# Operand loads in one queue, unused products first, other loads held back: an adapter and 4-bit feed-forward kernel

## The chip, the cores and the metric

The kernel runs on the 8 cores of one Trainium2 chip. Each core computes 512 of the 4096 tokens and none talks to another. The metric is the device time in microseconds of the slowest core, so what seven cores gain counts for nothing if the eighth does not. Each core has five engines with instruction streams of their own: TensorE (PE) multiplies, VectorE (DVE), ScalarE (ACT) and GpSimd (POOL) work elementwise, SyncE (SP) issues transfers. They wait for each other by semaphores.

## The reference

Two stages and a residual, for x of 128 batches by 32 tokens by 512 features:

```
base = x @ W.T + b                            # 512 -> 512
y    = base + ((x @ A[slot]) @ B[slot]) * 2   # rank-16 adapter, one of 32 slots per batch
w_gu = scale[group] * (nibble - (zero + 1))   # 4-bit weights, 512 -> 2 * 1376
h    = silu(y @ w_gate) * (y @ w_up)
out  = x + h @ w_down                         # 4-bit weights, 1376 -> 512
```

All of it is float32 to the caller.

## The kernel before

Features lie on the partitions, tokens (512 of them, the widest product) on the free axis. The 512 features are KT = 4 quarters of 128 rows, the 1376 inner features FT = 11 tiles (the last of 96).

To multiply at the fast rate and still be exact enough, an operand is split in two values of a rounded type: x_hi is x rounded, x_lo is x minus x_hi, and so for the weights of the first stage, wc_hi and wc_lo. A rounding is one elementwise instruction over a 128x512 quarter, a remainder is a second. The first stage then is three products for each quarter k and each of four output blocks: wc_hi by x_hi, wc_hi by x_lo (`cond_high`), wc_lo by x_hi (`cond_low`); four quarters make 48 products at line 831.

PE's list at the beginning is `cond_high(0)`, `cond_low(0)`, `cond_high(1)`, `cond_low(1)`, `cond_high(2)`, the eight transposes of the gathered adapter rows (line 845), `cond_high(3)`, `cond_low(2)`, a small product that counts irregular groups (860), x by the adapters (864, eight products that the trace records as two each), `cond_low(3)`, and `adapters_up` (873), which add the adapter's second half to the first stage. Then come the gate and up products (895, 898) and the down products (912, 920) of the eleven tiles, in an order written out by hand. Nothing plans at run time but semaphores: each engine works through its list in order.

The queues at the beginning: SP issues x quarter 0, the small tables `ints` and `columns`, x quarters 1 to 3, then packed zeros and weights of the second stage, and waits for the adapters' gathered rows (`b_loaded`) before the rest. ACT's own queue issues the adapter indices, the four quarters of the first stage's weights (`wc_in`) with the identity between them, then loads its function table, runs one warm-up Silu (line 416), and rounds wc quarter 0, then x and wc quarters 1 to 3 in turn. DVE rounds x quarter 0, makes the row numbers of the adapters, and then all remainders; between them `check_groups` and `invert_scales`, later `count_odd`. POOL gathers the adapter rows by indirect transfers (two for `a_rows`, two for `b_in`) and then makes `ratios` and `squares`, which `count_odd` waits for. DVE goes on with the zeros (`prepare_gate_up_zeros`), the first weights (`sum_gate_up`), and masks the adapters' ranks (`ranks_masked`, line 651), which `adapters_up` waits for.

`gate` is a buffer of the second stage with nothing in it at the beginning. LN, 256, is half of a core's tokens.

Of the kernel before, what the change touches and what calls it, by code (L numbers as in the profile page):

```python
# [13 lines left out]
ACT = mybir.ActivationFunctionType  # L14
# [3 lines left out]
P = 128  # L18
D = 512
KT = D // P  # L20
# [8 lines left out]
LN = LB * T  # L29
# [67 lines left out]
def adaln_ffn(nc, xT, adapter_ints, ints, wcT, columns, lora_a, lora_b, q_gu, z_gu, z_gu_rows, q_d, q_d_tail, z_d, z_d_rows,  # L97
              identity,
              s_gu_rows, s_d_rows, outT):
    with ExitStack() as ctx:  # L100
# [3 lines left out]
        def sem(name):  # L104
            return ctx.enter_context(nc.semaphore(name))
# [74 lines left out]
        q_gu_loaded = [sem(f"q_gu_loaded{i}") for i in range(3)]  # L180
        q_d_loaded = [sem(f"q_d_loaded{i}") for i in range(3)]

        warm_step, dve_step = sem("warm_step"), sem("dve_step")
        rows_made, odd_made, odd_filled, odd_taken = (sem("rows_made"), sem("odd_made"), sem("odd_filled"),
                                                      sem("odd_taken"))
        inverse_made, ratios_made, squares_made = sem("inverse_made"), sem("ratios_made"), sem("squares_made")
        x_hi_made, x_lo_made, wc_hi_made = sem("x_hi_made"), sem("x_lo_made"), sem("wc_hi_made")
        wc_lo_made, first_x_hi_made = sem("wc_lo_made"), sem("first_x_hi_made")
        a_turned, a_made = sem("a_turned"), sem("a_made")
        ranks_filled, ranks_made = sem("ranks_filled"), sem("ranks_made")  # L190
        cond_filled, y_hi_made, y_lo_made = sem("cond_filled"), sem("y_hi_made"), sem("y_lo_made")
# [28 lines left out]

        def gu_made_of(m):
            return (first_gu_made, m + 1) if m < PREPARED else (gu_made, m + 1 - PREPARED)

        def x_hi_of(k):
            return (x_hi_made, k) if k else (first_x_hi_made, 1)

        def gu_bank(m, half):
            return m % 2 * 2 + half
# [25 lines left out]
        @block.sync  # L254
        def _(sp):
            def load_q_gu(i, tiles):
                words = slice(gu_words(tiles.start).start, gu_words(tiles.stop - 1).stop)
                for part in range(2):
                    sp.dma_start(q_gu_sb[part * P // 2:(part + 1) * P // 2, words], q_gu[:, words]
                                 ).then_inc(q_gu_loaded[i], 16)  # L260

            def load_z_gu(i):
                words = zeros_words(ZEROS_OF[i])
                sp.dma_start(zw_gu[:, words], z_gu[:, words]).then_inc(z_gu_loaded[i], 16)

            def load_z_d(i):
                tiles = DOWN_ZEROS_OF[i]
                words = slice(tiles.start * D_WORDS, tiles.stop * D_WORDS)
                sp.dma_start(zw_d[:, tiles.start:tiles.stop, :].rearrange("p g w -> p (g w)"), z_d[:, words]
                             ).then_inc(z_d_loaded[i], 16)  # L270

            def load_q_d(i, tiles):
                words = slice(tiles.start * D // 4, tiles.stop * D // 4)
                for part in range(2):
                    rows = slice(part * P // 2, (part + 1) * P // 2)
                    sp.dma_start(q_d_sb[rows, tiles.start:tiles.stop, :].rearrange("p m n -> p (m n)"), q_d[:, words]
                                 ).then_inc(q_d_loaded[i], 16)

            def load_q_d_tail():
                n = width(FT - 1) // 2  # L280
                for part in range(2):
                    sp.dma_start(q_d_sb[part * n:(part + 1) * n, FT - 1, :], q_d_tail).then_inc(q_d_loaded[2], 16)

            for k in range(KT):
                sp.dma_start(x_in[:, k, :], xT[k * P:(k + 1) * P, :]).then_inc(x_loaded[k], 16)  # L285
                if k == 0:
                    sp.dma_start(ints_sb[:], ints).then_inc(ints_loaded, 16)  # L287
                    sp.dma_start(columns_sb[:], columns).then_inc(columns_loaded, 16)  # L288
            load_z_gu(0)
            load_q_gu(0, range(0, EARLY))  # L290
            load_z_d(0)
            load_z_gu(1)
            sp.wait_ge(b_loaded, 16 * LG)
            load_q_d(0, range(0, EARLY))
            load_q_gu(1, range(EARLY, 2 * EARLY))
            load_q_d(1, range(EARLY, FT - 1))
            load_z_d(1)
            load_z_gu(2)
            load_z_gu(3)
            load_z_d(2)  # L300
            load_z_gu(4)
            load_q_gu(2, range(2 * EARLY, FT))
            load_q_d_tail()
            for i, (j, tokens) in enumerate(OUT_PARTS):
                sp.wait_ge(out_made, i + 1)
                sp.dma_start(outT[j * P:(j + 1) * P, tokens], x_in[:, j, tokens]).then_inc(out_stored, 16)
            sp.wait_ge(out_stored, 16 * len(OUT_PARTS))

        @block.gpsimd
        def _(pool):  # L310
            pool.memset(warm[:], 0.0).then_inc(warm_step, 1)

            def gather(out, table, rows_of, loaded):
                pool.indirect_dma_start(out, None, table, bass.IndirectOffsetOnAxis(ap=rows_of, axis=0)
# [32 lines left out]
            pool.wait_ge(rows_made, 1)  # L347
            for g in range(LG):
                gather(a_rows[:, g, :], lora_a, rows[:, g:g + 1], a_loaded[g])
            for g in range(LG):  # L350
                gather(b_in[:, g, :], lora_b, rows[:, g:g + 1], b_loaded)
            make_ratios()
# [55 lines left out]
        @block.scalar  # L408
        def _(act):
            act.dma_start(adapter_ints_sb[:], adapter_ints).then_inc(adapter_ints_loaded, 16)  # L410
            for k in range(KT):
                if k == 2:
                    act.dma_start(ident[:], identity).then_inc(ident_loaded, 16)
                act.dma_start(wc_in[:, k, :], wcT[k * P:(k + 1) * P, :]).then_inc(wc_loaded[k], 16)
            act.wait_ge(warm_step, 1)
            act.activation(warm[:], warm[:], ACT.Silu).then_inc(warm_step, 1)

            def x_high(k):
                act.wait_ge(x_loaded[k], 16)
                act.activation(x_hi[:, k, :], x_in[:, k, :], ACT.Copy).then_inc(x_hi_made, 1)  # L420

            def w_high(k):
                act.wait_ge(wc_loaded[k], 16)
# [3 lines left out]
                act.wait_ge(a_turned, g + 1)  # L427
                act.activation(a_sb[:, g, :], gu_ps[:, g, :], ACT.Copy).then_inc(a_made, 1)

            w_high(0)  # L430
            for k in range(1, KT):
                x_high(k)
                w_high(k)
            def first_weights(m):
                act.wait_ge(gu_summed, m + 1)
# [90 lines left out]
        def _(dve):  # L526
# [5 lines left out]
                instruction.then_inc(dve_step, 1)  # L532
                dve.wait_ge(dve_step, steps[0])

            def first_x_high():
                dve.wait_ge(x_loaded[0], 16)
                dve.tensor_copy(x_hi[:, 0, :], x_in[:, 0, :]).then_inc(first_x_hi_made, 1)

            def x_low(k):
                dve.wait_ge(*x_hi_of(k))  # L540
                dve.tensor_tensor(x_lo[:, k, :], x_in[:, k, :], x_hi[:, k, :].bitcast(F32),  # L541
                                  ALU.subtract).then_inc(x_lo_made, 1)

# [109 lines left out]
                                  rank_mask.unsqueeze(2).to_broadcast([P, LB, T]), ALU.mult  # L653
                                  ).then_inc(ranks_made, 1)

            first_x_high()
            adapter_rows()
            for k in range(3):
                x_low(k)
                if k == 2:  # L660
                    check_groups()
                    invert_scales()
                w_low(k)
            x_low(3)
            count_odd()
            w_low(3)
# [152 lines left out]
        def _(pe):  # L819
# [12 lines left out]
                              start=(k == 0 and w is wc_hi and v is x_hi), stop=False)  # L832

            def cond_high(k):
                cond_part(k, wc_hi, x_hi, (wc_hi_made, k + 1), x_hi_of(k))
                cond_part(k, wc_hi, x_lo, (wc_hi_made, k + 1), (x_lo_made, k + 1))

            def cond_low(k):
                cond_part(k, wc_lo, x_hi, (wc_lo_made, k + 1), x_hi_of(k))

            def turn_adapters(g):
                pe.wait_ge(a_loaded[g], 16)
                for k in range(KT):
                    part = slice(k * P, (k + 1) * P)
                    mm = pe.transpose(gu_ps[:, g, part], a_rows[:, g, part], ident[:])  # L845
                mm.then_inc(a_turned, 1)

            cond_high(0)
            cond_low(0)
# [239 lines left out]
```

## Time and profile before

| what | value |
|---|---|
| median of 3 runs | 96.33 us (96.09 to 96.51) |
| the profiled execution | 96.4 us |
| its span, slowest core | 94.2 us (92.8 to 94.2 over the cores) |
| PE busy | 84.3 us, 89% of the span |
| first product of PE, core 5 | 5.77 us |
| DMA | 7.60 MB in all |

The span is the time from the first to the last instruction of a core; some 2 us of the measured time lie around it. The profile shows the slowest core, here core 5, and every other one can be asked for. Matmuls overlap in the records, so the time that one takes is read from the distance between the starts of two, or from the chain of waits.

### The profile page before, as it was taken

The page shows a single profiled execution, that of the slowest core. Times are in us where ns is not written, and L with a number is a line of the kernel's source. Part 1 is how long each engine was busy: PE and PEld are TensorE (multiplying, and loading weights), DVE is VectorE, ACT ScalarE, POOL GpSimd, SP SyncE. Part 2 cuts the span into 40 slices and gives each one's busy share as a digit, 9 for nine tenths or more (in the row PEclk, how much of TensorE's full clock was granted, in tenths as well). Part 3 has the DMA queues.
Part 4 walks back from the last instruction along what each step waited for, and adds up shares of the span by engine and source line. Part 5 has one row for each costly group of instructions (what it writes and reads, how often), then busy time and mean ns, then how long its engine had stood idle before and what let it go on. Part 6 is the DMA issues. An engine that isn't in the chain of part 4 may idle for free.

```text
span 94.2 us, 1224 instructions; the slowest of 8 cores (92.8 to 94.2 us)
## 1 busy us (share of the span) xinstructions
PE 84.3 (89%) x354; PEld 65.7 (70%) x354; DVE 72.3 (77%) x147; ACT 62.6 (66%) x98; POOL 40.5 (43%) x51
## 2 busy tenths in 40 slices
PE   0059899999999999999999999999999999999930
PEld 0047587878888778788786787878778887768810
DVE  0440497767669897999899998999999777799670
ACT  0440725527587888879879697987978778688200
POOL 1087106000000219876937478484765808248000
PEclk9999999999999999999999999999999999999995
DMA  1899999629799200000000000000000000000084
GB/s 32 241 182 279 302 302 268 204 60 159 202 221 244 59 0 0 0 0 0 0 3 0 7 0 0 0 0 0 0 0 0 3 0 7 0 0 3 0 303 142
DMA packets 4855, 7.60 MB, mean 81 GB/s; under 512 B 1040, under 2 KB 2544, under 8 KB 4848
## 3 DMA queue, kind: packets, MB, share of 16 engines
q1 hardware_dynamic: 3664, 5.35, 22.6%
q10 hardware_dynamic: 864, 1.12, 4.5%
q0 software_dynamic: 320, 1.05, 3.5%
q8 instruction: 3, 0.05, 0.2%
q14 instruction: 4, 0.03, 0.1%
HBM read 6.46 MB, written 1.05 MB: 80 GB/s over the span
## 4 chain that ended last, share of the span: by engine, by line
PE 84%; DMA 8%; SPq 1%; ACT 1%; DVEq 1%; issue 1%; DVE 0%
PE psum L895 23%; PE psum L898 22%; PE psum L920 11%; PE psum L912 11%; PE psum L831 9%; DMA x_in<-xT 8%; PE psum L864 4%; PE psum L873 4%; PE psum L845 1%; DVEq L100 1%; ACT x_hi L420 1%; ACT wc_hi L424 1%; SPq L288 0%; SPq L287 0%; SPq L285 0%
## 5 line engine op out<-in xcount | busy, mean ns | idle before, releaser
L895 PE MATMUL psum<-y_hi,gu_w 128*128 128x512 f32 (+1 forms) x88 | 35.8, 407 | 0.0
L898 PE MATMUL psum<-y_lo,gu_w 128*128 128x512 f32 (+1 forms) x88 | 34.8, 395 | 0.0
L691 DVE TENSOR_SCALAR psum<-psum,ratios 128x512 f32<-128x512 f32 (+1 forms) x31 | 22.9, 756 | 3.0 <-PE psum L898 2.7
L455 ACT ACTIVATE psum<-psum,ratios 128x512 f32<-128x512 f32 (+1 forms) x33 | 21.4, 667 | 3.7 <-PE psum L898 3.6
L474 ACT ACTIVATE psum<-psum,ratios 128x512 f32<-128x512 f32 x34 | 20.5, 661 | 2.5 <-PE psum L920 2.5
L895 PEld LDWEIGHTS psum<-y_hi,gu_w 128*128 128x128 f32 (+1 forms) x88 | 16.3, 186 | 6.5 <-ACT psum L455 1.2
L898 PEld LDWEIGHTS psum<-y_lo,gu_w 128*128 128x128 f32 (+1 forms) x88 | 16.4, 186 | 3.5
L344 POOL TENSOR_SCALAR d_w<-d_sum 128x512 fp32r<-128x512 uint8 (+1 forms) x11 | 6.9, 630 | 24.0 <-DVE d_sum L645 23.8
L920 PE MATMUL psum<-x_lo,d_w 128*128 128x512 f32 (+1 forms) x44 | 17.2, 395 | 0.0
L912 PE MATMUL psum<-x_hi,d_w 128*128 128x512 f32 (+1 forms) x44 | 17.2, 395 | 0.0
L366 POOL TENSOR_TENSOR x_lo<-h_in,x_hi 128x512 fp32r<-128x512 f32 x10 | 12.9, 1294 | 0.8
L336 POOL TENSOR_SCALAR gu_w<-gu_sum 128x1024 fp32r<-128x1024 uint8 (+1 forms) x8 | 8.2, 1021 | 7.9 <-DVE gu_sum L637 7.7
L831 PE MATMUL psum<-x_hi,wc_hi 128*128 128x512 f32 x16 | 5.5, 473 | 6.1 <-ACT wc_hi L424 6.1
L920 PEld LDWEIGHTS psum<-x_lo,d_w 128*128 128x128 f32 (+1 forms) x44 | 8.3, 189 | 2.0
L912 PEld LDWEIGHTS psum<-x_hi,d_w 128*128 128x128 f32 (+1 forms) x44 | 8.3, 188 | 2.0
L700 DVE SCALAR_TENSOR_TENSOR h_in<-psum,columns_sb,gate 128x512 f32<-128x512 f32 (+1 forms) x11 | 8.2, 747 | 1.6 <-ACT gate L469 1.5
L469 ACT ACTIVATE gate<-psum,columns_sb 128x512 f32<-128x512 f32 (+1 forms) x11 | 7.6, 688 | 2.7 <-PE psum L898 2.7
L831 PEld LDWEIGHTS psum<-x_hi,wc_hi 128*128 128x128 f32 x16 | 3.3, 221 | 7.0 <-ACT wc_hi L424 6.5
L360 POOL TENSOR_SCALAR x_hi<-h_in 128x512 fp32r<-128x512 f32 x10 | 6.4, 642 | 3.9 <-DVE h_in L700 3.2
L541 DVE TENSOR_TENSOR x_lo<-x_in,x_hi 128x512 fp32r<-128x512 f32 x4 | 2.8, 688 | 4.5 <-issue 4.2
L420 ACT ACTIVATE x_hi<-x_in 128x512 fp32r<-128x512 f32 x3 | 1.9, 632 | 6.1 <-DMA x_in<-xT 6.1
L436 ACT ACTIVATE gu_w<-gu_sum,columns_sb 128x1024 fp32r<-128x1024 uint8 x3 | 3.3, 1145 | 3.3 <-DVE gu_sum L637 3.3
(59 smaller groups left out, 91.9 us busy)
## 6 DMA issues: line engine op xcount, KB each, us to landing
x_in<-xT SPq DMA_DIRECT2D x4, 256.0 KB, 2.7
wc_in<-wcT ACTq DMA_DIRECT2D x4, 256.0 KB, 7.8
q_gu_sb<-q_gu SPq DMA_DIRECT2D x4, 192.0 KB, 8.7
outT<-x_in SPq DMA_DIRECT2D x3, 256.0 KB, 2.4
q_gu_sb<-q_gu SPq DMA_DIRECT2D x2, 304.0 KB, 6.4
q_d_sb<-q_d SPq DMA_DIRECT2D x2, 224.0 KB, 5.5
zw_gu<-z_gu SPq DMA_DIRECT2D x1, 256.0 KB, 13.8
outT<-x_in SPq DMA_DIRECT2D x2, 128.0 KB, 2.5
```

Source lines behind the costliest of these rows:

```text
L336: pool.tensor_scalar(gu_w[:, m % GU_SLOTS, 0:n], gu_sum[:, m % SUM_SLOTS, 0:n // 2].bitcast(U8), 1.0, BIAS, ALU.mult, ALU.add).then_inc(gu ...
L366: pool.tensor_tensor(h_lo[0:n, m % H_SLOTS], h_in[0:n, m % 2], h_hi[0:n, m % H_SLOTS].bitcast(F32), ALU.subtract).then_inc(h_lo_made, 1)
L455: act.activation(gu_ps[0:n, bank, :], gu_ps[0:n, bank, :], ACT.Copy, scale=r_gu[0:n, m, 0, g:g + 1]).then_inc(gu_passed[bank], 1)
L469: act.activation(gate[0:n, m % 2], gu_ps[0:n, bank, :], ACT.Silu, scale=s_gu[0:n, m, 0, GU_GROUPS - 1:GU_GROUPS]).then_inc(gu_passed[bank], 1)
L474: act.activation(down_ps[:, j, :], down_ps[:, j, :], ACT.Copy, scale=r_d[:, j, m:m + 1]).then_inc(down_passed[j], 1)
L691: dve.tensor_scalar(gu_ps[0:n, bank, :], gu_ps[0:n, bank, :], r_gu[0:n, m, 1, g:g + 1], None, ALU.mult).then_inc(gu_passed[bank], 1)
L700: dve.scalar_tensor_tensor(h_in[0:n, m % 2], gu_ps[0:n, bank, :], s_gu[0:n, m, 1, GU_GROUPS - 1:GU_GROUPS], gate[0:n, m % 2], ALU.mult, AL ...
L831: pe.matmul(down_ps[:, j, :], w[:, k, j * P:(j + 1) * P], v[:, k, :], start=(k == 0 and w is wc_hi and v is x_hi), stop=False)
L895: pe.matmul(out, w, y_hi[:, g, :], start=(g == 0), stop=False, skip_group_check=(g > 0))
L898: pe.matmul(out, w, y_lo[:, g, :], start=False, stop=True, skip_group_check=(g > 0)).then_inc(gu_filled[bank], 1)
L912: pe.matmul(down_ps[:, j, :], down_weight(m, j), h_hi[0:width(m), m % H_SLOTS], start=(m == 0), stop=False, skip_group_check=(m > 0))
L920: pe.matmul(down_ps[:, j, :], down_weight(m, j), h_lo[0:width(m), m % H_SLOTS], start=False, stop=True, skip_group_check=(m > 0)).then_inc ...
```

## The change

SP issues the quarters of x and of the first stage's weights in turn, x first, and then waits for the last of both before it issues anything else. ACT issues only the adapter indices at once; `ints`, `columns` and `identity` follow when x quarter 0 has landed, ahead of the table load in ACT's list. POOL fills 256 columns of `gate` with ones, and PE multiplies them five times into a bank that is overwritten later, before its first useful product. POOL waits for the last quarters of x and wc between the gathers of `a_rows` and those of `b_in`. DVE rounds all four quarters of x, ACT only the weights.

```diff
--- before.py
+++ after.py
@@ -180,12 +180,12 @@
         q_gu_loaded = [sem(f"q_gu_loaded{i}") for i in range(3)]
         q_d_loaded = [sem(f"q_d_loaded{i}") for i in range(3)]
 
-        warm_step, dve_step = sem("warm_step"), sem("dve_step")
+        warm_step, dve_step, gate_set = sem("warm_step"), sem("dve_step"), sem("gate_set")
         rows_made, odd_made, odd_filled, odd_taken = (sem("rows_made"), sem("odd_made"), sem("odd_filled"),
                                                       sem("odd_taken"))
         inverse_made, ratios_made, squares_made = sem("inverse_made"), sem("ratios_made"), sem("squares_made")
         x_hi_made, x_lo_made, wc_hi_made = sem("x_hi_made"), sem("x_lo_made"), sem("wc_hi_made")
-        wc_lo_made, first_x_hi_made = sem("wc_lo_made"), sem("first_x_hi_made")
+        wc_lo_made = sem("wc_lo_made")
         a_turned, a_made = sem("a_turned"), sem("a_made")
         ranks_filled, ranks_made = sem("ranks_filled"), sem("ranks_made")
         cond_filled, y_hi_made, y_lo_made = sem("cond_filled"), sem("y_hi_made"), sem("y_lo_made")
@@ -221,9 +221,6 @@
         def gu_made_of(m):
             return (first_gu_made, m + 1) if m < PREPARED else (gu_made, m + 1 - PREPARED)
 
-        def x_hi_of(k):
-            return (x_hi_made, k) if k else (first_x_hi_made, 1)
-
         def gu_bank(m, half):
             return m % 2 * 2 + half
 
@@ -283,9 +280,9 @@
 
             for k in range(KT):
                 sp.dma_start(x_in[:, k, :], xT[k * P:(k + 1) * P, :]).then_inc(x_loaded[k], 16)
-                if k == 0:
-                    sp.dma_start(ints_sb[:], ints).then_inc(ints_loaded, 16)
-                    sp.dma_start(columns_sb[:], columns).then_inc(columns_loaded, 16)
+                sp.dma_start(wc_in[:, k, :], wcT[k * P:(k + 1) * P, :]).then_inc(wc_loaded[k], 16)
+            sp.wait_ge(x_loaded[KT - 1], 16)
+            sp.wait_ge(wc_loaded[KT - 1], 16)
             load_z_gu(0)
             load_q_gu(0, range(0, EARLY))
             load_z_d(0)
@@ -309,6 +306,7 @@
         @block.gpsimd
         def _(pool):
             pool.memset(warm[:], 0.0).then_inc(warm_step, 1)
+            pool.memset(gate[:, 0, 0:LN], 1.0).then_inc(gate_set, 1)
 
             def gather(out, table, rows_of, loaded):
                 pool.indirect_dma_start(out, None, table, bass.IndirectOffsetOnAxis(ap=rows_of, axis=0)
@@ -347,6 +345,8 @@
             pool.wait_ge(rows_made, 1)
             for g in range(LG):
                 gather(a_rows[:, g, :], lora_a, rows[:, g:g + 1], a_loaded[g])
+            pool.wait_ge(x_loaded[KT - 1], 16)
+            pool.wait_ge(wc_loaded[KT - 1], 16)
             for g in range(LG):
                 gather(b_in[:, g, :], lora_b, rows[:, g:g + 1], b_loaded)
             make_ratios()
@@ -408,16 +408,12 @@
         @block.scalar
         def _(act):
             act.dma_start(adapter_ints_sb[:], adapter_ints).then_inc(adapter_ints_loaded, 16)
-            for k in range(KT):
-                if k == 2:
-                    act.dma_start(ident[:], identity).then_inc(ident_loaded, 16)
-                act.dma_start(wc_in[:, k, :], wcT[k * P:(k + 1) * P, :]).then_inc(wc_loaded[k], 16)
+            act.wait_ge(x_loaded[0], 16)
+            act.dma_start(ints_sb[:], ints).then_inc(ints_loaded, 16)
+            act.dma_start(columns_sb[:], columns).then_inc(columns_loaded, 16)
+            act.dma_start(ident[:], identity).then_inc(ident_loaded, 16)
             act.wait_ge(warm_step, 1)
             act.activation(warm[:], warm[:], ACT.Silu).then_inc(warm_step, 1)
-
-            def x_high(k):
-                act.wait_ge(x_loaded[k], 16)
-                act.activation(x_hi[:, k, :], x_in[:, k, :], ACT.Copy).then_inc(x_hi_made, 1)
 
             def w_high(k):
                 act.wait_ge(wc_loaded[k], 16)
@@ -427,9 +423,7 @@
                 act.wait_ge(a_turned, g + 1)
                 act.activation(a_sb[:, g, :], gu_ps[:, g, :], ACT.Copy).then_inc(a_made, 1)
 
-            w_high(0)
-            for k in range(1, KT):
-                x_high(k)
+            for k in range(KT):
                 w_high(k)
             def first_weights(m):
                 act.wait_ge(gu_summed, m + 1)
@@ -532,12 +526,12 @@
                 instruction.then_inc(dve_step, 1)
                 dve.wait_ge(dve_step, steps[0])
 
-            def first_x_high():
-                dve.wait_ge(x_loaded[0], 16)
-                dve.tensor_copy(x_hi[:, 0, :], x_in[:, 0, :]).then_inc(first_x_hi_made, 1)
+            def x_high(k):
+                dve.wait_ge(x_loaded[k], 16)
+                dve.tensor_copy(x_hi[:, k, :], x_in[:, k, :]).then_inc(x_hi_made, 1)
 
             def x_low(k):
-                dve.wait_ge(*x_hi_of(k))
+                dve.wait_ge(x_hi_made, k + 1)
                 dve.tensor_tensor(x_lo[:, k, :], x_in[:, k, :], x_hi[:, k, :].bitcast(F32),
                                   ALU.subtract).then_inc(x_lo_made, 1)
 
@@ -653,14 +647,17 @@
                                   rank_mask.unsqueeze(2).to_broadcast([P, LB, T]), ALU.mult
                                   ).then_inc(ranks_made, 1)
 
-            first_x_high()
+            x_high(0)
             adapter_rows()
             for k in range(3):
+                if k >= 1:
+                    x_high(k)
                 x_low(k)
                 if k == 2:
                     check_groups()
                     invert_scales()
                 w_low(k)
+            x_high(3)
             x_low(3)
             count_odd()
             w_low(3)
@@ -832,11 +829,11 @@
                               start=(k == 0 and w is wc_hi and v is x_hi), stop=False)
 
             def cond_high(k):
-                cond_part(k, wc_hi, x_hi, (wc_hi_made, k + 1), x_hi_of(k))
+                cond_part(k, wc_hi, x_hi, (wc_hi_made, k + 1), (x_hi_made, k + 1))
                 cond_part(k, wc_hi, x_lo, (wc_hi_made, k + 1), (x_lo_made, k + 1))
 
             def cond_low(k):
-                cond_part(k, wc_lo, x_hi, (wc_lo_made, k + 1), x_hi_of(k))
+                cond_part(k, wc_lo, x_hi, (wc_lo_made, k + 1), (x_hi_made, k + 1))
 
             def turn_adapters(g):
                 pe.wait_ge(a_loaded[g], 16)
@@ -844,6 +841,10 @@
                     part = slice(k * P, (k + 1) * P)
                     mm = pe.transpose(gu_ps[:, g, part], a_rows[:, g, part], ident[:])
                 mm.then_inc(a_turned, 1)
+
+            pe.wait_ge(gate_set, 1)
+            for _ in range(5):
+                pe.matmul(gu_ps[:, 0, 0:LN], gate[:, 0, 0:P], gate[:, 0, 0:LN], start=True, stop=True)
 
             cond_high(0)
             cond_low(0)
```

## Rows read from the trace of the kernel before

**Rows 1.** The page: busy time of each engine.

```profile
PE 84.3 (89%) x354; PEld 65.7 (70%) x354; DVE 72.3 (77%) x147; ACT 62.6 (66%) x98; POOL 40.5 (43%) x51
```

**Rows 2.** Chain of waits, core 5: start us, us, what.

```profile
2.11 7.88 DMA x_in<-xT
...
17.11 2.76 PE psum L831 x12
...
19.99 3.65 PE psum L864 x16
...
24.57 2.59 PE psum L873 x12
```

**Rows 3.** Waits of PE until 30 us: us in total, times, longest.

```profile
PE psum L831 <- ACT wc_hi L424: 6.1, 2, 5.8
```

**Rows 4.** Timeline, core 5: start us, us, engine, line, operation.

```profile
2.61 0.93 ACTq L414 DMA_DIRECT2D wc_in<-wcT  x2
3.45 0.43 DVE L537 CAST x_hi<-x_in 128x512 fp32r<-128x512 f32 x1 [3.45 <-DMA x_in<-xT]
3.57 1.28 ACT L416 ACT_TABLE_LOAD   x1 [3.57 <-issue]
5.77 1.35 PEld L831 LDWEIGHTS psum<-x_hi,wc_hi 128*128 128x128 f32 x4 [5.77 <-ACT wc_hi L424]
7.22 1.61 PEld L831 LDWEIGHTS psum<-x_lo,wc_hi 128*128 128x128 f32 x4
8.93 1.54 PEld L831 LDWEIGHTS psum<-x_hi,wc_lo 128*128 128x128 f32 x4
14.07 1.07 PE L831 MATMUL psum<-x_hi,wc_hi 128*128 128x512 f32 x4
```

**Rows 5.** Timelines of core 6 (first two lines) and of core 4.

```profile
6.09 1.35 PEld L831 LDWEIGHTS psum<-x_hi,wc_hi 128*128 128x128 f32 x4 [6.09 <-ACT wc_hi L424]
9.24 0.95 PEld L831 LDWEIGHTS psum<-x_hi,wc_lo 128*128 128x128 f32 x4
...
3.97 0.43 DVE L537 CAST x_hi<-x_in 128x512 fp32r<-128x512 f32 x1 [3.97 <-DMA x_in<-xT]
6.07 1.35 PEld L831 LDWEIGHTS psum<-x_hi,wc_hi 128*128 128x128 f32 x4 [6.07 <-ACT wc_hi L424]
11.07 1.32 PEld L831 LDWEIGHTS psum<-x_hi,wc_hi 128*128 128x128 f32 x4 [0.24 <-issue]
14.49 1.07 PE L831 MATMUL psum<-x_hi,wc_hi 128*128 128x512 f32 x4
```

**Rows 6.** Windows, core 5: busy by engine, clock, DMA share, GB/s.

```profile
0.00:6.00 6.00, 0.23 (x1) 0.23 (x2) 1.85 (x7) 2.12 (x3) 1.46 (x6) 1.00 0.60 138
6.00:12.00 6.00, 5.68 (x15) 4.17 (x16) 1.77 (x4) 1.90 (x4) 2.99 (x4) 1.00 0.98 278
```

**Rows 7.** Timeline, core 5: the warm-up memset on POOL.

```profile
0.74 0.10 POOL L311 MEMSET warm<- 128x1 f32 x1 [0.29 <-POOLq L1080]
```

**Rows 8.** Timeline, core 5: POOL, DVE and SP's queue.

```profile
8.86 0.95 POOL L314 DMA_INDIRECT b_in<-lora_b,rows  x1 [0.27 <-issue]
...
12.49 0.17 DVE L561 SCALAR_TENSOR_TENSOR group_wrap<-ints_sb 128x15 f32<-128x15 int32 x1
...
14.23 0.61 POOL L322 TENSOR_TENSOR ratios<-columns_sb,inverse 128x66 f32<-128x66 f32 x1 [4.43 <-DVE inverse L571]
...
15.90 0.22 DVE L575 TENSOR_SCALAR in_range<-squares 128x102 f32<-128x102 f32 x1 [0.25 <-POOL squares L328]
...
19.26 1.09 SPq L276 DMA_DIRECT2D q_d_sb<-q_d  x2
19.62 0.35 DVE L621 TENSOR_SCALAR q_gu_sb<-q_gu_sb,ints_sb 128x256 uint32<-128x256 uint32 x1 [1.36 <-DMA q_gu_sb<-q_gu]
...
23.68 0.42 DVE L651 TENSOR_TENSOR ranks<-psum,columns_sb 128x256 f32<-128x256 f32 x1 [0.51 <-PE psum L864]
```

**Rows 9.** Windows, core 1 (PE alone), after PE's last product.

```profile
91.50:92.00 0.50, 0.00 (x0) 1.00 0.82 279
```

## What the change will do to the time

> **What bounds the kernel now.** I read the page first [rows 1]: TensorE (PE) is busy 84.3 of 94.2 us. The chain of waits in order of time [rows 2] says where the rest is: it is the transfer of an x quarter until 9.99 (2.11 and 7.88), two roundings of ScalarE (ACT), and from 11.2 on PE alone, line after line, without a piece of waiting. The list of waits of PE has one entry for the first 30 us [rows 3]: 6.1 us for wc_hi, 5.8 of them before its first product. So whatever moves PE's work at the beginning moves the end by as much, and nothing behind 25 us is touched by this change except by loads that come later.
>
> The other loss is pace. The timeline of core 5 [rows 4] shows the first three groups of four weight loads starting at 5.77, 7.22 and 8.93: 1.71 us for four, 0.427 us a product, 512 columns at 1.2 GHz. The chain's 12 products from 17.11 take 2.76, 0.230 each, the 2.4 GHz level [rows 2] (the granted clock is printed as 1.00 all along, so the spacing has to be read). When the pace doubles differs by core although PE works without a gap [rows 5]: on core 6 in the group of 9.24, which takes 0.95, so about 3.3 us after its start at 6.09; on core 4, started at 6.07, the group of 11.07 still takes 1.32, against 0.9 for a fast one, and what follows is fast, so about 6.1 us after. Read this way, from the same two kinds of row, cores 0, 6 and 7 change after 3.3 to 3.5 us, cores 1, 3 and 5 after 4.6 to 4.9, cores 2 and 4 after 5.9 and 6.1.
>
> **The change, part by part.** *ACT's start.* Now its DMA issues end at 3.54, the table load, the warm Silu and the rounding of wc quarter 0 follow, and PE starts at 5.77: 2.20 us from the table load to PE [rows 4]. After the change ACT first waits for x quarter 0 (3.45 on core 5, 3.97 on core 4 [rows 4, 5]) and only then issues three DMAs, 0.48 each with what lies between (two take 0.93 at 2.61), 1.44 us; the table load is queued behind them. 3.45 + 1.44 + 2.20 = 7.09: PE's first useful product is 1.3 us later than now. x quarter 0 may land a little sooner with nothing beside it, at most by the 0.4 us that one issue takes; core 4 is 0.5 later. I take 7.1, with 6.7 and 7.6 as the ends. The weight quarter is no bound: at the 278 GB/s of [rows 6] it lands 0.95 us behind x, long before ACT has finished the table load.
>
> *x and weights in one queue.* Now x quarter 1 lands at 9.99 and PE, done with its first 12 products, waits for it. SP's queue then has 8 quarters of 256 KB, 2.10 MB, beside 0.17 MB of small loads and 0.52 MB of two gathers, 2.79 MB up to the last quarter. The windows [rows 6] move 0.83 MB by 6 us and 2.50 by 12, the rest at 278 GB/s takes 1.0: all has landed at T = 13.0. The quarters come evenly, so quarter 1 of both by about 7.5, quarter 2 by about 11. PE started at 7.1 needs quarter 1 at 9.9 at the earliest, quarter 2 at 12.6, quarter 3 at 15.5 (24 and 36 products further): no transfer stops it. That is worth something only if PE is otherwise ready: at full pace the 24 products of the first two quarters take 24 x 0.230 = 5.5, end at 12.6, and the next group, now at 14.07 [rows 4], begins 1.45 us sooner.
>
> *Unused products.* Five 256-column float32 products; the like are recorded as two each (the chain has 16 records of L864's eight products in 3.65 us [rows 2], 0.228 each, and about twice that at the low pace). 10 x 0.427 = 4.3 us. They wait for a memset of 256 columns, which the trace doesn't have: between 0.10 (one column [rows 7]) and 0.61 us (ratios, 66 columns of a dearer operation [rows 8]), behind 0.84; I take 0.3, nearest to the plain memset. So they run from 1.2 to 5.5 and delay nothing. Then PE idles until 7.1, 1.6 us. What they give: with 4.3 us of work, 3 of the 8 cores would have reached the high level (3.3 to 3.5), 5 would not (4.6 and more) [rows 5]. Those stay low through the pause, and I take it that from 7.1 on they need as long again as a core needs now from its first product, 3.3 to 6.1 us, since no core in the trace changed sooner. A core once fast stays so over 1.6 us: core 1's PE is done before 90 and its granted clock still reads 1.00 in the half microsecond to 92.0 [rows 9].
>
> For a core that starts anew, each us at the low level loses 1 - 0.230/0.427 = 0.46 us. The longest time seen, 6.1 us, loses 2.8: the first two quarters end at 7.1 + 5.5 + 2.8 = 15.4. The change is worse here than it looks: today the low pace is largely hidden behind the wait for x (core 5 waits until 11.22 anyway), and that cover goes. Against 14.49 on core 4 and 14.07 on core 5, the two slowest cores now, this is 0.9 to 1.3 later. The time is that of the slowest core of eight, so the cores that win don't count.
>
> A rule speaks against this view. By the Trainium skill, "TensorE: Matmul & The Clock Gate", section "What's actually happening", the throttled state is the default and activity releases it, so that filler ahead of the operands would pay. By it, if the filler's 4.3 us are enough on every core, the gain would be the 1.45 us above; by the rows of the eight cores it is enough on three.
>
> *VectorE (DVE) rounds x.* Three more casts of 0.43 [rows 4]. DVE's list after wc_hi(0) at 7.0: w_low(0), then cast, x_low, w_low for each quarter, 0.43 + 0.69 + 0.69 = 1.8, so x_lo(1) is ready at 8.8, x_lo(2) at 10.6, and with 1.6 for groups and reciprocal (12.49 to about 14.1) x_lo(3) at 14.0 [rows 8]: each ahead of PE's need. ACT loses three roundings of 0.63 which it had idle time for. Worth nothing, unless a transfer is late.
>
> *Loads and gathers held back.* POOL's wait holds the two b gathers and behind them ratios and squares; SP's wait holds z_gu, q_gu and z_d. From T: two gathers of 0.95 with 0.27 before each, 2.4; ratios to squares 14.23 to 15.87, 1.6; DVE from count_odd at 15.90 to the end of ranks_masked(1) at 24.10 is 8.2, less idle 1.4 and 0.5, so 6.3 [rows 8]. T + 10.3 = 23.3. PE asks for that now at 25.0 (24.57 and two of the twelve in 2.59 [rows 2]), and at 23.6 if it gained 1.45: a cover of 0.3 us for the gain, over 2 where PE is late. The odd count is ready at T + 4.8 = 17.8, PE asks for it at 18.3 at the earliest. q_gu and z_gu are 0.58 MB; with the gathers' 0.52 MB they take 4.0 us at 278 GB/s and 2 us from issue to the first landing, so T + 6 = 19.0, and DVE comes to them at T + 6.5 = 19.5. Nothing on the path in my case; if T slips by 1 us the fast case loses 0.7. b_in lands about 20.5 rather than 19.26, when SP's wait for it ends [rows 8], and SP's later loads by about 1 us later, with PE's use of them as late.
>
> **Sum.** ACT's start +1.3; wait for x quarter 1 gone, pace lost uncovered: on the slowest core +0.9 to +1.3, with a late x (7.6) up to +1.8. I take +1.1. The profiled execution took 96.4 us with a span of 94.2 (2.2 around it), the median of the runs is 96.33: 96.4 + 1.1 = 97.5, and against the median 97.4.
>
> **Rivals.** *A, faster: the filler leaves every core fast at 7.1,* because the pause of 1.6 us doesn't undo what the filler built up. For it: 1.2 + 6.1, the longest delay seen, is 7.3, about when the real work starts, so if the pause does no harm all are fast with it. Against it: five of eight cores needed more unbroken work than the filler has, and no row shows a core that changed across a pause at the low level. Decides: the spacing of the first real weight loads on the slowest core, 0.23 or 0.43. Price -1.45, less 0.1 for the bound of DVE: 95.0. *B, no change: the slowest core changes early,* 4 us or less after 7.1. 4 x 0.46 = 1.8 gives 14.4 for the first two quarters, between core 5's 14.07 and core 4's 14.49: 96.3. For it the three cores at 3.3 to 3.5; against it that all of eight must. *C, loads too late:* with T at 15 instead of 13, DVE's ranks end at 25.3 and, with q_gu landing at T + 6.5 = 21.5 and whatever is behind, PE's adapter products come up to 1 us behind my case: 98.3. Against it the sum of bytes at a rate that [rows 6] hold for 12 us.
>
> **How the numbers follow.** My case 0.56, A 0.24, B 0.15, C 0.05. The likeliest case alone reaches from 96.8 to 98.1 (7.6 for the start, 6.1 us of low pace). The range takes in B and the upper edge of A: 95.2 to 98.1. About 0.5% (0.5 us) is what a measurement can tell from no change: slower is my case and C, 0.59 after what B shares with it; within it 0.17; faster 0.24.
>
> **What would show it.** In the profile after: table load at about 4.9 rather than 3.57, first useful product near 7.1, filler from 1.2 to 5.5 with a gap behind it, weight loads spaced 0.43 on the slowest cores until 10.5 to 13.5 and 0.23 on others from the start, no wait of PE for x or wc after 7.1. The slowest and the fastest core should lie further apart than now, by up to 2.5 us. The prediction is wrong if all eight cores are fast at the first useful product, or if ACT's table load is not behind the three issues.

## The result, and the profile after

| | before | after |
|---|---|---|
| median | 96.3 us | 97.47 us |
| ratio | | 1.011 (95% interval 1.0085 to 1.0135) |
| span of the slowest core, profiled | 94.2 us | 95.9 us (core 6) |
| span of the fastest core | 92.8 us | 92.9 us (core 1) |
| first useful product | 5.6 to 6.9 us | 7.2 to 8.1 us |

The change makes the kernel about 1.1 us slower. (Some medians below hold executions in which cores of a die ran at a reduced clock, as happens with any kernel; the ratios leave those out, so ratios are what is compared, and in one trace two such cores are not read.) The profiled execution of after took 97.85 us.

The page of after, against [rows 1]: PE's busy time has grown by 4.6 us, the unused products; three roundings have gone from ACT to DVE.

```profile
span 95.9 us, 1247 instructions; the slowest of 8 cores (92.9 to 95.9 us)
PE 88.9 (93%) x364; PEld 69.3 (72%) x364; DVE 73.6 (77%) x150; ACT 60.6 (63%) x95; POOL 40.0 (42%) x52
```

The timeline of its slowest core, 6, answers to [rows 4] and to core 4 in [rows 5] (start us, us, engine, line, operation):

```profile
1.14 3.92 PEld L847 LDWEIGHTS psum<-gate 128*128 128x128 f32 x10 [1.14 <-POOL gate L309]
3.91 0.37 ACTq L412 DMA_DIRECT2D ints_sb<-ints  x1
...
5.02 0.97 ACTq L414 DMA_DIRECT2D ident<-identity  x1
...
6.02 1.28 ACT L416 ACT_TABLE_LOAD   x1 [6.02 <-issue]
...
8.09 1.35 PEld L828 LDWEIGHTS psum<-x_hi,wc_hi 128*128 128x128 f32 x4 [3.04 <-ACT wc_hi L420]
...
11.25 1.61 PEld L828 LDWEIGHTS psum<-x_hi,wc_lo 128*128 128x128 f32 x4
...
12.95 1.27 PEld L828 LDWEIGHTS psum<-x_hi,wc_hi 128*128 128x128 f32 x4
14.27 0.88 PEld L828 LDWEIGHTS psum<-x_lo,wc_hi 128*128 128x128 f32 x4
```

Three things are to be seen. ACT issues from 3.91 to 5.99, where three issues take 2.1 us and not 1.44, and only then loads its table; PE starts at 8.09. The filler runs from 1.14 at the low pace (ten loads in 3.92). And the useful products of this core are at the low pace once more, until about 14.2, 6.1 us after their start (read from the spacing; the granted clock of this core is printed as 1.00 all along).

Not all cores look like that. These are weight loads of core 1, the fastest, and then of core 0:

```profile
7.31 0.77 PEld L828 LDWEIGHTS psum<-x_hi,wc_hi 128*128 128x128 f32 x4 [2.26 <-ACT wc_hi L420]
8.11 0.88 PEld L828 LDWEIGHTS psum<-x_lo,wc_hi 128*128 128x128 f32 x4
...
7.57 0.77 PEld L828 LDWEIGHTS psum<-x_hi,wc_hi 128*128 128x128 f32 x4 [2.52 <-ACT wc_hi L420]
8.39 0.98 PEld L828 LDWEIGHTS psum<-x_lo,wc_hi 128*128 128x128 f32 x4
9.47 1.61 PEld L828 LDWEIGHTS psum<-x_hi,wc_lo 128*128 128x128 f32 x4
11.18 1.51 PEld L828 LDWEIGHTS psum<-x_hi,wc_hi 128*128 128x128 f32 x4
12.73 0.88 PEld L828 LDWEIGHTS psum<-x_lo,wc_hi 128*128 128x128 f32 x4
```

Core 1 is at the high pace from its first useful product on. Core 0 starts at the high pace, falls back at about 9.2 although PE has been working since 7.57, and is at the high pace again from 12.7. The windows of core 0 (PE's busy time and instructions, granted clock, DMA share, GB/s) say the same by the granted clock: full, and then 0.52, the 1.2 GHz level.

```profile
7.70:8.90 1.20, 1.20 (x6) 1.00 0.92 295
9.00:12.00 3.00, 3.00 (x9) 0.52 0.99 285
```

Cores 2, 4 and 7 are like core 1; cores 0, 3 and 5 fall back; core 6 never left the low level before 14. So seven of the eight are fast at their first useful product in this execution. The slowest core sets the time.

Seven is not a fixed number. The kernel without the two waits (a later experiment) has the same lists of PE and ACT up to there, and in its trace four of eight cores are fast at their first useful product (0, 3, 6 and 7, of which 3 and 6 fall back). Its cores 1 and 0:

```profile
7.15 1.35 PEld L824 LDWEIGHTS psum<-x_hi,wc_hi 128*128 128x128 f32 x4 [2.10 <-ACT wc_hi L416]
...
7.69 0.76 PEld L824 LDWEIGHTS psum<-x_hi,wc_hi 128*128 128x128 f32 x4 [2.64 <-ACT wc_hi L416]
```

### The profile page after: what moved, and what is told of

Read it like the earlier page. It is cut to its first block, busy times and chain, and to the rows that moved or that the text cites. A ratio compares the mean times of both kernels' runs of the same rounds, so it can differ in the third digit from the quotient of the medians.

```text
span 95.9 us, 1247 instructions; the slowest of 8 cores (92.9 to 95.9 us)
## 1 busy us (share of the span) xinstructions
PE 88.9 (93%) x364; PEld 69.3 (72%) x364; DVE 73.6 (77%) x150; ACT 60.6 (63%) x95; POOL 40.0 (42%) x52
## 4 chain that ended last, share of the span: by engine, by line
PE 88%; DMA 3%; ACTq 2%; ACT 2%; DVEq 1%; issue 0%; DVE 0%
PE psum L896 22%; PE psum L899 21%; PE psum L828 14%; PE psum L913 11%; PE psum L921 11%; PE psum L865 4%; PE psum L874 4%; DMA x_in<-xT 3%; ACT L416 1%; ACTq L414 1%; PE psum L842 1%; ACTq L413 1%; DVEq L100 1%; ACT wc_hi L420 1%; ACTq L412 0%
## 5 line engine op out<-in xcount | busy, mean ns | idle before, releaser
L847 PE MATMUL psum<-gate 128*128 128x256 f32 x10 | 4.6, 650 | 1.1 <-POOL gate L309 1.1
L621 DVE TENSOR_SCALAR q_d_sb<-q_d_sb,ints_sb 128x128 uint32<-128x128 uint32 (+1 forms) x11 | 5.4, 486 | 0.0
(61 smaller groups left out, 93.6 us busy)
```

## The experiments

The theory after reading the traces: the loss is ACT's order, which starts PE 1.5 to 2 us later (core by core it is 0.7 to 2.0) and opens a pause behind the unused products, at whose cost the slowest core is at the low pace all the same. Rival F: the unused products are what decides, for better or worse. Rival H: the loads held back set the end.

**The unused products taken out.**

```diff
-            pe.wait_ge(gate_set, 1)
-            for _ in range(5):
-                pe.matmul(gu_ps[:, 0, 0:LN], ...)
```

> The changed kernel without the five unused products. All cores should then be at the low pace at their first product (7.2 to 8.1 us) and rise 3.3 to 6.1 us later. Theory P (the changed kernel is slow because ACT's order starts PE 1.5 to 2 us late and the slowest core is at the low pace for up to 6.1 us all the same, as core 6 was): the slowest core is as now, 97.5 to 98.0, ratio 1.012 to 1.02, but the fastest cores lose 1.5 us of span (93 to 94.5 or more). Rival F (the filler helps the slowest core too): 98.5 or more, ratio 1.023 or more. Rival H (the held-back loads set the time): 97.4, nothing changes, and the spans of all cores stay where they are.

Measured: 97.59 us, ratio 1.0153 (1.0128 to 1.0178). All eight cores start at 7.1 to 8.0 us at the low pace; the spans are 94.1 to 95.4 us, the slowest core hardly different from after's, the fastest 1.2 us worse than its fastest. The weight loads of core 6:

```profile
8.03 1.35 PEld L828 LDWEIGHTS psum<-x_hi,wc_hi 128*128 128x128 f32 x4 [8.03 <-ACT wc_hi L420]
...
12.90 1.06 PEld L828 LDWEIGHTS psum<-x_hi,wc_hi 128*128 128x128 f32 x4
```

So the filler does what it is for on most cores, and about 0.4% of it reaches the time of the slowest (the two intervals overlap). It is not the cause of the loss.

**Eight unused products instead of five.**

```diff
-            for _ in range(5):
+            for _ in range(8):
```

> Eight unused products instead of five, so that the filler reaches to between 6.7 and 8.0 us and no pause of about 2 us lies ahead of the first useful product. Theory P: no core is at the low pace at its first product and none falls back behind it; the slowest core is then like the fast cores of the changed kernel (spans 92.9 to 93.8), 95.5 to 96.2, ratio 0.992 to 0.999. Rival F: the filler's gain is nothing on the slowest core, so 97.4 or, where the filler delays the start, up to 97.8. Rival H: 97.4, since loads and not PE set the time.

Measured: 96.89 us, ratio 1.006 (1.0027 to 1.0093). The trace bears out the pace: all eight cores are fast at their first useful product and none falls back. Core 2, where PE pauses longest, 1.0 us between the filler's end and its first useful product, is an example:

```profile
1.14 4.99 PEld L847 LDWEIGHTS psum<-gate 128*128 128x128 f32 x16 [1.14 <-POOL gate L309]
7.52 0.79 PEld L828 LDWEIGHTS psum<-x_hi,wc_hi 128*128 128x128 f32 x4 [1.40 <-ACT wc_hi L420]
```

The size was too optimistic: 0.992 to 0.999 was expected. The chain of waits of its slowest core, 5 (span 94.9), shows why. It no longer passes through PE's first products but through the loads held back and DVE's list behind them, up to y_lo, the remainder of the first stage's result, which the gate and up products need (start us, us, what):

```profile
4.00 9.71 DMA wc_in<-wcT
...
14.16 0.53 SPq L256
14.73 6.75 DMA q_gu_sb<-q_gu
...
25.08 0.34 DVE ranks L645
...
27.59 0.76 DVE y_lo L681
28.39 0.50 PE psum L899
```

About half of the loss goes with the pause and the low pace (1.011 against 1.006, with intervals that just overlap); behind it lies a second bound. The slowest core of after does not show it, but its fast cores 2, 4 and 7 do: their PE waits 0.2 to 0.3 us for y_lo.

**The small loads behind the first rounding.** ACT loads its table at once, rounds wc quarter 0, and only then waits for x quarter 0 (long there) and issues `ints`, `columns` and `identity`.

```diff
-            act.wait_ge(x_loaded[0], 16)
-            act.dma_start(ints_sb[:], ints)...      # and columns, identity
             act.activation(warm[:], warm[:], ACT.Silu)...
+            w_high(0)
+            act.wait_ge(x_loaded[0], 16)
+            act.dma_start(ints_sb[:], ints)...      # and columns, identity
```

> The changed kernel with ACT's wait and its three small loads moved behind the rounding of wc quarter 0, so that table load and Silu run at once. Theory P: the first useful product at 5.2 to 5.8 us instead of 7.2 to 8.1, no pause behind the filler (which ends at 5.4 to 5.8), all cores at the high pace by about 7 us: 95.0 to 95.8, ratio 0.986 to 0.995. Rival F: start 2 us sooner but at the low pace as before: 96.3, ratio 1.00. Rival H: 97.4, or later if small loads come later (DVE needs them at about 11 us).

Measured: 96.06 us, ratio 0.9999 (0.9966 to 1.0031). The whole loss of the change is gone with ACT's order, the first useful product comes at 5.1 to 5.4, every core is fast by about 7 and the spans lie within 92.6 to 93.5. But it is no faster than before, where a ratio of 0.986 to 0.995 was expected. Chain of waits, core 5:

```profile
4.00 8.66 DMA wc_in<-wcT
12.74 0.33 SPq L261
13.11 0.53 SPq L256
13.68 6.37 DMA q_gu_sb<-q_gu
20.15 0.36 DVE q_gu_sb L616
...
23.65 0.33 DVE ranks L646
...
26.15 0.76 DVE y_lo L682
26.96 0.51 PE psum L900
```

The last wc quarter lets SP issue q_gu, which lands at 20.05, and DVE works through its list up to y_lo, which PE waits for. This is rival H's chain, on the path only when PE is early. PE also waited up to 1.1 us for `identity` here.

**The same without the unused products.**

```diff
-            for _ in range(5):
-                pe.matmul(gu_ps[:, 0, 0:LN], ...)
```

> Small loads behind the rounding of wc quarter 0, but no unused products: all cores start at 5.1 to 5.5 us at the low pace and rise 3.3 to 6.1 us later. Theory two bounds: the low pace costs up to 2.4 us on the first 12 products, of which the wait for the held-back loads at 20 to 24 us hides about half: 96.3 to 97.0, ratio 1.002 to 1.009. Rival (the filler is worth its full low pace, 2 us or more, when PE starts early): 97.5 or more, ratio 1.015. Rival (it is worth nothing here, the held loads hide it all): 96.1, ratio 1.000.

Measured: 95.89 us, ratio 0.9988 (0.9956 to 1.002), the rival "worth nothing here". Cores 0 and 5 are at the low pace until about 11 us (the last core, 7, until 11.6), and no loss is left of it: on core 5 the chain is again wc, q_gu (landing at 20.85), DVE, y_lo. I had expected half to be hidden.

**The kernel before with only the unused products.**

```diff
+            pool.memset(gate[:, 0, 0:LN], 1.0).then_inc(gate_set, 1)
+            for _ in range(5):      # on PE, after a wait for gate_set
+                pe.matmul(gu_ps[:, 0, 0:LN], ...)
```

> The kernel before with only the memset and the five unused products added. First product at 5.7 to 6.9 as now, the filler ends at 5.8, so there is hardly a pause. Theory P: the first 12 products take 2.8 instead of up to 5.1 us but then wait for x quarter 1 until 10 to 11.2, so the gain is only what cores lost at the low pace behind that wait: 0 to 0.6 us, 95.7 to 96.3, ratio 0.994 to 1.00; if a core falls back in the wait of 2 to 3 us for x quarter 1, up to 1 us slower. Rival F: 96.3, no difference in the pace. Rival H: 96.3.

Measured: ratio 1.0007 (0.997 to 1.0043). Its trace is read without cores 4 and 5. Of the other six, core 3 was at the low pace at 6.26, the five others fast (spans 93.0 to 93.6). Core 2 afterwards waited 1.39 us for the roundings of quarter 1, whose x comes late:

```profile
8.01 0.87 PEld L832 LDWEIGHTS psum<-x_hi,wc_lo 128*128 128x128 f32 x4
10.26 0.77 PEld L832 LDWEIGHTS psum<-x_hi,wc_hi 128*128 128x128 f32 x4 [1.39 <-ACT wc_hi L425]
```

The pace gained ahead of a transfer that is not there is given back in the wait for it, as the prediction had it for the kernel before.

**The waits of SP and POOL for the last quarters taken out.**

```diff
-            sp.wait_ge(x_loaded[KT - 1], 16)
-            sp.wait_ge(wc_loaded[KT - 1], 16)
...
-            pool.wait_ge(x_loaded[KT - 1], 16)
-            pool.wait_ge(wc_loaded[KT - 1], 16)
```

> The changed kernel without the waits of SP and POOL for the last quarters of x and wc; ACT's order and the five unused products stay. Theory two bounds (PE's late start and pace bound the slowest core of the changed kernel; the held-back loads only bound a core whose PE is fast): the slowest core gains nothing, 97.0 to 97.6, ratio 1.007 to 1.015, while the fast cores may gain. Rival H (held-back loads alone explain the loss): 96.3 or less, ratio 1.002 or less. Rival contention (q_gu beside x and wc delays the operands): 98 or more.

Measured: 98.15 us, ratio 1.0201 (1.0159 to 1.0244). Not faster, so the held loads alone do not explain the loss (the kernel with the small loads at once, below, shows it more cleanly: it keeps both waits and loses nothing); but it is 0.9% slower than after, beyond my upper end of 1.015 and at the number of the contention rival. What the trace shows is not its mechanism, a wait of PE for x or wc: PE's late start is the same (7.1 to 8.0), and on two cores a new wait appears, for `identity` (0.6 us on core 0, 2.7 on core 7), which may hide a gain. Its two slowest cores are core 4 (95.8 us), at the low pace from 8.01 as core 6 was, and core 7 (95.7 us), fast but with this wait of PE:

```profile
PE psum L838 <- DMA ident<-identity: 2.7, 1, 2.7
```

**The same two waits taken out, with the small loads behind the first rounding; and only SP's.**

```diff
             # ACT's list as in the third experiment
-            sp.wait_ge(x_loaded[KT - 1], 16)
-            sp.wait_ge(wc_loaded[KT - 1], 16)
-            pool.wait_ge(...)                 # both, only in the first of the two kernels
```

> ACT's wait and its three small loads behind the rounding of wc quarter 0, and no waits of SP and POOL for the last quarters. Theory two bounds: with both taken away the time falls below that of either alone, 95.0 to 95.6, ratio 0.987 to 0.994. Rival PE alone (the kernel with the small loads moved was already all that there is to gain, and its lost time is PE's own): 96.1, ratio 0.998 to 1.002. Rival contention (gathers and q_gu share the bandwidth with x and wc, PE waits for quarter 1 to 3): 96.3 or more, with waits of PE for wc_hi or x_hi over 1 us.

> As the run before, but POOL's wait stays and only SP's goes. The chain of waits of the kernel with the small loads moved went from the last wc quarter (12.7) over SP's issue of q_gu to its landing at 20.05 and DVE's sums, so theory SP (SP's wait is the one that costs): ratio 0.987 to 0.995, like without both. Rival POOL (POOL's wait holds the gathers, ratios and squares, so the odd count and the ranks are late all the same): ratio 0.997 to 1.002.

Measured: 101.13 us, ratio 1.0512 (1.0474 to 1.055), and 99.83 us, ratio 1.0403 (1.0372 to 1.0435). This is the study's largest miss: a gain of 1% was expected and 4 to 5% were lost, and it was the same wait in both. The chain and a wait of PE of the second kernel, core 7:

```profile
5.67 12.15 DMA ident<-identity
17.82 0.04 issue
17.87 1.97 PE psum L841 x8
...
PE psum L841 <- DMA ident<-identity: 4.4, 1, 4.4
```

The windows of PE on that core (granted clock behind the count of instructions):

```profile
17.90:19.80 1.90, 1.90 (x9) 0.50 0.19 73
...
23.00:23.80 0.80, 0.80 (x4) 1.00 1.35 185
```

`identity` is 64 KB, issued on ACT's queue at 5.67, and lands 12.15 us later. SP meanwhile has issued everything up to its next wait, 3 MB in all: eight quarters and 1.0 MB of packed weights and zeros. ints and columns, ahead of `identity` in ACT's queue, were late as well (DVE waited 2.9 and 2.7 us for them). PE pays twice: it waits 4.4 us, and behind the wait its granted clock reads 0.50 until about 22, so that 12 products take 4.05 us against 2.76 in [rows 2]. With SP's wait in place the same load, issued at about the same time, let PE go on by 13.3 to 14.2. So SP's wait is not idle caution: in this kernel, with the small loads issued late, it decides whether they land in time. Why they come so late without it (the order in which two queues are served) no run shows.

**The small loads at once.** ACT's wait alone is removed; the holds stay.

```diff
-            act.wait_ge(x_loaded[0], 16)
```

> The changed kernel with ACT's wait for x quarter 0 taken out: the three small loads are issued at once, the rest stays, the holds too. Theory held chain (with PE fast from 5.3 us the end is set by the last wc quarter, SP's issue of q_gu behind it, its landing at 20 us and DVE's list up to y_lo, as in the kernel with the small loads moved): 95.7 to 96.2, ratio 0.997 to 1.003; identity is no wait of PE any more. Rival small loads (it was the late identity and tables alone that kept that kernel from gaining): 95.0 to 95.4, ratio 0.988 to 0.993.

Measured: 96.78 us beside 96.83 for the kernel before, ratio 0.9973 (0.9928 to 1.0018). One line undone takes the whole loss away. The table load starts at 2.62 and no core waits for identity; the chain of core 5 is the held one again:

```profile
4.00 9.53 DMA wc_in<-wcT
...
14.55 6.18 DMA q_gu_sb<-q_gu
...
24.34 0.33 DVE ranks L644
```

**The small loads at once, without SP's wait; without both waits; with ACT rounding x.**

```diff
-            act.wait_ge(x_loaded[0], 16)
-            sp.wait_ge(x_loaded[KT - 1], 16)
-            sp.wait_ge(wc_loaded[KT - 1], 16)
-            pool.wait_ge(...)                 # both, in the second kernel
+            x_high(k)                         # on ACT ahead of w_high(k), k = 1 to 3, in the third
```

> Small loads at once, and SP's wait taken out as well; POOL's stays. Theory starved small loads (without SP's wait, a small load issued late in the other queue lands up to 12 us after its issue behind SP's full queue; issued at once it has landed before that): no wait for ints, columns or identity, q_gu lands 2 us or more sooner than 20, DVE's chain is shorter: 94.8 to 95.4, ratio 0.985 to 0.993. Rival contention (SP's wait is needed in itself, since q_gu and z_gu take bandwidth from the adapter rows and the last quarters): 97 or more, ratio 1.01 or more. Rival PE (PE is the bound again at its own pace): 95.9, ratio 1.00.

> As the run before, with POOL's wait out too. Theory starved small loads: the b gathers and the ratios come 3 us sooner, odd count and ranks are no wait, but four gathers share with x and wc until 12 us: 94.8 to 95.6, ratio 0.985 to 0.995. Rival (the b gathers beside x and wc cost PE waits for the quarters): ratio 1.00 to 1.01.

> Small loads at once, no wait of SP, and ACT rounds x quarters 1 to 3 as in the kernel before, in turn with the weights. Theory (who rounds x is worth nothing, since both engines have idle time ahead of 17 us): within 0.3% of the same kernel with DVE rounding. Rival (DVE's three casts of 0.43 lie on its chain to the ranks): 0.5 to 1.2 us faster than that kernel. Rival (ACT's list delays the weights): 0.3 us or more slower.

Measured: 1.0031 (0.9995 to 1.0066), 0.9948 (0.9898 to 0.9999), 1.0056 (1.0001 to 1.0111). Small loads issued at once don't starve: that part of the theory holds, the 4 to 5% are gone. The gain of 0.7 to 1.5% that was expected beyond does not come with SP's wait alone. Its chain, core 7, and a wait of PE on core 0:

```profile
4.00 10.95 DMA wc_in<-wcT
...
15.72 0.94 POOL b_in L310
...
18.59 0.37 POOL squares L324
...
PE psum L839 <- DMA a_rows<-lora_a,rows: 1.1, 1, 1.1
```

The last wc quarter lands at 14.95, against 13.53 in the chain of the kernel with SP's wait. I take the reason to be that q_gu and z_gu are under way before it has landed; that is argued, not shown. The adapter rows are late by up to 1.1 us, and POOL's wait for that quarter holds the b gathers and squares. Without POOL's wait as well, the b gathers go out at 8 to 10 us; this is the best ratio of the study and inside what was expected of it, but its interval ends at 0.9999, and its median (96.81) is that of the kernel before. I don't call it a gain. Rounding on ACT rather than DVE came out 0.25% slower than the same kernel with DVE, within both intervals: no difference shown.

## Why the prediction came out as it did

The time, 97.4 for 97.47, and the mechanism of my case are right: ACT's order starts PE late, the pace is low on the slowest core, and that core sets the time. Not every step was, and that the number is met so closely is in part luck, as the fourth point says.

- *ACT's start.* Direction right, term too small: 7.1 was taken with 7.6 as the upper end, measured 7.2 to 8.1. The step that fell short is "three DMAs, 0.48 each": on core 6 they took 0.37, 0.69 and 0.97. Why the later ones are longer stays open. It is not only that SP issues at the same time: the longest, at 5.02, comes after SP's last issue (4.01 to 4.44), and before, with both queues issuing, two took 0.93 [rows 4].
- *The unused products.* Their start (1.14 against 1.2), the memset (0.32 against 0.3) and the low pace are right; that 3 of the 8 cores would be fast and 5 not is wrong for this trace, where seven were (four in the other trace with the same lists). The reason given, "since no core in the trace changed sooner", did not carry over to work with a pause in it. The change of pace came on those cores in the pause or at the end of the filler (its ten loads take 3.91 us on all of them): the eight delays in the trace before were measured in unbroken work, and I let nothing happen during the pause. That was rival A's argument for itself.
- *"A core once fast stays so over 1.6 us"* is wrong in a way that I had not considered. It stays so over the pause, which was 1.8 us on core 0, but cores 0, 3 and 5 fell back 0.8 to 1.7 us after work had begun again. The row I used [rows 9] shows a core that idles and is read while idle; it can't show what comes after.
- *The slowest core.* 6.1 us of low pace at 0.46 us each was the term, and core 6 had it: the group behind its first two quarters began on PE at 16.34 (its load at 16.11), against the 15.4 of the sum. The 0.9 is the later start, 8.09 for 7.1. So on this core the change cost more than the +1.1 of the sum: its span is 1.7 above the slowest one before. The median is met because the traced execution is worse than most: over the executions behind the ratio the slowest span was 94.4 to 95.9, in the middle 95.4, which is 1.1 to 1.2 above 94.2. That many of them had a slowest core less late or less slow than core 6 was not in the sum; there the luck lies.
- *Rival A's price.* The adapter products of core 1 begin 1.40 sooner than on core 5 before (24.57 [rows 2]), as the arithmetic of 1.45 has it. But they begin only 0.54 sooner than on core 1 itself before, and its span was 92.8 and is 92.9. Core 1 before and after:

```profile
23.71 2.59 PE psum L873 x12
...
23.17 2.59 PE psum L874 x12
```

And the kernels in which all cores are fast by about 7 or from their first useful product came to ratios of 0.9999 and 1.006, not to 95.0. The step "a cover of 0.3 us for the gain" was too generous. T itself was right (the last wc quarter landed at 12.2 to 13.6 on the cores of after, where the sum had 13.0), but what hangs on it was later: POOL's first b gather starts 0.7 us behind the landing where 0.27 was taken, and in the kernel with the small loads moved q_gu landed 7.4 us behind it (12.66 and 20.05) where the sum had 6. The chain there also ends in y_lo, which the sum did not follow.
- *DVE rounds x: nothing,* stands (0.9975 between the two kernels, unresolved). *Loads held back: nothing on the path in my case,* stands for after's slowest core, whose chain is PE all through; that they protect the small loads I did not see.

By the Trainium skill, "TensorE: Matmul & The Clock Gate", section "What's actually happening", activity releases the throttled default. The traces agree (at their first useful product eight of eight cores are fast with eight unused products, seven and four of eight in two traces with five, none without), and the rule weighed against my view was right on more cores than my view; it did not decide the time, since the late start came with it.

## What to carry to other kernels

Ask of every issue and wait put into an engine's list what stands behind it there: one wait on ACT, meant for three loads that nobody needed before 11 us, delayed the table load, the first rounding and all of PE. Warm-up work was sure to help the pace only where it reached nearly up to the real work; with a pause of about 2 us behind it some cores were slow again, at once or 0.8 to 1.7 us later. Where another chain sets the end, it is worth nothing. In a kernel whose time is that of the slowest of eight cores, a gain on seven is none, while removing one bound of two close ones shows nothing until the other is gone too.

## What the runs showed of the hardware

- The high level was there after a pause of 1.8 us and was lost about 1.6 us into the work that followed (core 0, at about 9.2, after products from 7.57); it was back by 12.7. With eight products instead of five and pauses of at most 1.0 us, none of the eight cores lost it.
- A 64 KB load took 12.15 us when issued on ACT's queue at 5.67, behind two small loads of that queue, while SP's queue was given 3 MB; two kernels lost 4 to 5% by it. Issued at 2.14 it was no wait for any engine.
- ACT's three DMA issues of small loads took 0.34 to 1.09 us each over the eight cores of after, from about 3.5 on; issued from 1.17 on, as in the kernel with the small loads at once, 0.45 each.
